# Wider rounding correction and f32 pre-round values in the quantisers of a two-layer kernel

### What does this kernel compute?

```python
def act_quant(x):
    scale = 127.0 / clip(max(abs(x), axis=-1, keepdims=True), 1e-05)
    return clip(round(x * scale), -128, 127) / scale

# layer 1, attention: bitlinear = rmsnorm, act_quant, times a ternary weight
q, k, v = bitlinear(x, nq, wq), bitlinear(x, nk, wk), bitlinear(x, nv, wv)
gk = bitlinear(bitlinear(x, ngk1, wgk1), ngk2, wgk2, bgk2)   # 1024 -> 16 -> 1024
o = gla_scan(q, k, v, log_sigmoid(gk) / 16) * silu(bitlinear(x, ng, wg))
x = layernorm(x + bitlinear(o, no, wo))

# layer 1, feed-forward (1024 -> 4096 -> 1024)
h = act_quant(x) @ w1q.T
h = silu(depthwise_conv1d(h, conv_w, conv_b))
x = layernorm(x + act_quant(h) @ w2q.T)
```

### Which lines change?

The scaled value before rounding is kept in an f32 buffer instead of a bf16 one: the existing `WF` in the attention, two new tiles `ZF` and `Z2F` in the feed-forward. The scale row `UB` that multiplies the hidden activations becomes f32. Behind the conversion, the comparisons with +0.5 and -0.5 become a ladder: with +-0.5 and +-1.5 in the input projections (four passes), with +-0.5 to +-9.5 in the 16-wide gate quantiser, the output quantiser and the last token's quantiser (twenty passes), and with +-0.5 to +-7.5 in the two feed-forward quantisers (sixteen passes). The number subtracted afterwards follows (2, 10 or 8 for 1). The output quantiser keeps the product with the norm weights from its maximum, where the kernel before made it a second time.

```diff
# input projections, 5 per block, two tiles each
-                    p1 = P.op(en, lambda v, tt=tt, Zb=Zb: v.tensor_mul(
-                        Zb[:], X2[:, tt, :], NB[:, 0:1024]),
-                        after=[d_nb, x2tok, vt, zb_free[tt]])
+                    p1 = P.op("v", lambda v, tt=tt, Zf=Zf: v.tensor_mul(
+                        Zf, X2[:, tt, :], NB[:, 0:1024]),
+                        after=[d_nb, x2tok, vt, wf_free])
...
-                    o3 = P.op("v", lambda v, Zb=Zb, Tb=Tb, Db=Db: v.tensor_sub(
-                        Db[:], Zb[:], Tb[:]), after=[half_toks[tt], vt])
+                    o3 = P.op("v", lambda v, Zf=Zf, Tb=Tb, Db=Db: v.tensor_sub(
+                        Db[:], Zf, Tb[:]), after=[half_toks[tt], vt])
                     o4 = P.op("v", lambda v, Tb=Tb, Db=Db: v.scalar_tensor_tensor(
                         Tb[:], Db[:], 0.5, Tb[:], ALU.is_ge, ALU.add), after=[o3])
+                    o4b = P.op("v", lambda v, Tb=Tb, Db=Db: v.scalar_tensor_tensor(
+                        Tb[:], Db[:], 1.5, Tb[:], ALU.is_ge, ALU.add), after=[o4])
                     o5 = P.op("v", lambda v, Tb=Tb, Db=Db: v.scalar_tensor_tensor(
-                        Tb[:], Db[:], -0.5, Tb[:], ALU.is_gt, ALU.add), after=[o4])
+                        Tb[:], Db[:], -0.5, Tb[:], ALU.is_gt, ALU.add), after=[o4b])
+                    o5b = P.op("v", lambda v, Tb=Tb, Db=Db: v.scalar_tensor_tensor(
+                        Tb[:], Db[:], -1.5, Tb[:], ALU.is_gt, ALU.add), after=[o5])
+                    wf_free = o5b
...
# output quantiser, 16 chunks, two halves each
                     w1 = P.op("v", lambda v, half=half: v.tensor_mul(
-                        QSz[:], OG[:, half * 1024:(half + 1) * 1024],
-                        NOB[:, half * 1024:(half + 1) * 1024]), after=[m6, vt, d_nob])
+                        WFf[:, half * 1024:(half + 1) * 1024],
+                        OG[:, half * 1024:(half + 1) * 1024],
+                        NOB[:, half * 1024:(half + 1) * 1024]),
+                        after=[m6, vt, d_nob, wf_free])
...
-                    y1 = P.op("v", lambda v, half=half, Zb=Zb: v.tensor_mul(
-                        Zb[:], OG[:, half * 1024:(half + 1) * 1024],
-                        NOB[:, half * 1024:(half + 1) * 1024]),
-                        after=[vt, w7, zb_free[half]])
...
-                    o4 = P.op("v", lambda v, Tb=Tb, Db=Db: v.scalar_tensor_tensor(
-                        Tb[:], Db[:], 0.5, Tb[:], ALU.is_ge, ALU.add), after=[o3])
-                    o5 = P.op("v", lambda v, Tb=Tb, Db=Db: v.scalar_tensor_tensor(
-                        Tb[:], Db[:], -0.5, Tb[:], ALU.is_gt, ALU.add), after=[o4])
+                    for k in range(10):
+                        oprev = P.op("v", lambda v, k=k, Tb=Tb, Db=Db:
+                                     v.scalar_tensor_tensor(
+                            Tb[:], Db[:], k + 0.5, Tb[:], ALU.is_ge, ALU.add),
+                            after=[oprev])
+                        oprev = P.op("v", lambda v, k=k, Tb=Tb, Db=Db:
+                                     v.scalar_tensor_tensor(
+                            Tb[:], Db[:], -k - 0.5, Tb[:], ALU.is_gt, ALU.add),
+                            after=[oprev])
...
# hidden activations (_act_quant_fm), 4 quarters, 16 pieces each
-        o4 = P.op("v", lambda v, QT=QT, QD=QD: v.scalar_tensor_tensor(
-            QT[:, 0:piece], QD[:, 0:piece], 0.5, QT[:, 0:piece], ALU.is_ge,
-            ALU.add), after=[o3])
-        o5 = P.op("v", lambda v, QT=QT, QD=QD: v.scalar_tensor_tensor(
-            QT[:, 0:piece], QD[:, 0:piece], -0.5, QT[:, 0:piece], ALU.is_gt,
-            ALU.add), after=[o4])
+        for k in range(8):
+            oprev = P.op("v", lambda v, k=k, QT=QT, QD=QD: v.scalar_tensor_tensor(
+                QT[:, 0:piece], QD[:, 0:piece], k + 0.5, QT[:, 0:piece],
+                ALU.is_ge, ALU.add), after=[oprev])
+            oprev = P.op("v", lambda v, k=k, QT=QT, QD=QD: v.scalar_tensor_tensor(
+                QT[:, 0:piece], QD[:, 0:piece], -k - 0.5, QT[:, 0:piece],
+                ALU.is_gt, ALU.add), after=[oprev])
...
# feed-forward input (_l1f_x3_s2), 4 quarters, 4 tiles each: the same ladder with range(8)
+    o3 = P.op("v", lambda v, Zf=Zf, Tb=Tb, Db=Db: v.tensor_sub(
+        Db[:], Zf[:], Tb[:]), after=[s1toks[tt], vt])
...
+        ZF = sb("b_zf", [128, 1024], F32, st_)
+        Z2F = sb("b_z2f", [128, 1024], F32, st_)
...
-        UB = sb("b_ub", [128, 1024], BF16, st_)
+        UB = sb("b_ub", [128, 1024], F32, st_)
```

More of the change, by code:

```diff
@@ L952, in stage_l1attn @@
         nb_free2 = [None, None]
+        wf_free = None
         zb_free = [None, None]
@@ L990, in stage_l1attn @@
             stt = c3
+            WFf = WF[:, :, :].rearrange("p c n -> p (c n)")
             for pi, (pnm, wnm, nnm, dout) in enumerate(NPROJ):
@@ L997, in stage_l1attn @@
                 for tt in range(2):
-                    en = "v"
                     Zb, Ib, Tb, Db = (QSz, QSi, QSt, QSd) if tt == 0 else (Q2z, Q2i, Q2t, Q2d)
+                    Zf = WFf[:, tt * 1024:(tt + 1) * 1024]
                     CLx = CL if tt == 0 else CL2
-                    p1 = P.op(en, lambda v, tt=tt, Zb=Zb: v.tensor_mul(
-                        Zb[:], X2[:, tt, :], NB[:, 0:1024]),
-                        after=[d_nb, x2tok, vt, zb_free[tt]])
+                    p1 = P.op("v", lambda v, tt=tt, Zf=Zf: v.tensor_mul(
+                        Zf, X2[:, tt, :], NB[:, 0:1024]),
+                        after=[d_nb, x2tok, vt, wf_free])
                     nb_free2[tt] = p1
-                    p2 = P.op("v", lambda v, Zb=Zb, CLx=CLx: v.reduce_max(
-                        CLx[:, 4:5], Zb[:], axis=AXX, apply_absolute_value=True),
+                    p2 = P.op("v", lambda v, Zf=Zf, CLx=CLx: v.reduce_max(
+                        CLx[:, 4:5], Zf, axis=AXX, apply_absolute_value=True),
                         after=[p1])
@@ L1019, in stage_l1attn @@
                     vt = p6
-                    q1 = P.op("s", lambda s, Zb=Zb, CLx=CLx: s.activation(
-                        Zb[:], Zb[:], AF.Identity, scale=CLx[:, 7:8]),
+                    q1 = P.op("s", lambda s, Zf=Zf, CLx=CLx: s.activation(
+                        Zf, Zf, AF.Identity, scale=CLx[:, 7:8]),
                         after=[p6, stt])
-                    o1 = P.op("s", lambda s, Zb=Zb, Ib=Ib: s.activation(
-                        Ib[:], Zb[:], AF.Identity), after=[q1])
+                    o1 = P.op("s", lambda s, Zf=Zf, Ib=Ib: s.activation(
+                        Ib[:], Zf, AF.Identity), after=[q1])
                     o2 = P.op("s", lambda s, Ib=Ib, Tb=Tb: s.activation(
@@ L1030, in stage_l1attn @@
                     Zb, Ib, Tb, Db = (QSz, QSi, QSt, QSd) if tt == 0 else (Q2z, Q2i, Q2t, Q2d)
+                    Zf = WFf[:, tt * 1024:(tt + 1) * 1024]
                     CLx = CL if tt == 0 else CL2
-                    o3 = P.op("v", lambda v, Zb=Zb, Tb=Tb, Db=Db: v.tensor_sub(
-                        Db[:], Zb[:], Tb[:]), after=[half_toks[tt], vt])
+                    o3 = P.op("v", lambda v, Zf=Zf, Tb=Tb, Db=Db: v.tensor_sub(
+                        Db[:], Zf, Tb[:]), after=[half_toks[tt], vt])
                     o4 = P.op("v", lambda v, Tb=Tb, Db=Db: v.scalar_tensor_tensor(
                         Tb[:], Db[:], 0.5, Tb[:], ALU.is_ge, ALU.add), after=[o3])
+                    o4b = P.op("v", lambda v, Tb=Tb, Db=Db: v.scalar_tensor_tensor(
+                        Tb[:], Db[:], 1.5, Tb[:], ALU.is_ge, ALU.add), after=[o4])
                     o5 = P.op("v", lambda v, Tb=Tb, Db=Db: v.scalar_tensor_tensor(
-                        Tb[:], Db[:], -0.5, Tb[:], ALU.is_gt, ALU.add), after=[o4])
+                        Tb[:], Db[:], -0.5, Tb[:], ALU.is_gt, ALU.add), after=[o4b])
+                    o5b = P.op("v", lambda v, Tb=Tb, Db=Db: v.scalar_tensor_tensor(
+                        Tb[:], Db[:], -1.5, Tb[:], ALU.is_gt, ALU.add), after=[o5])
+                    wf_free = o5b
                     q7 = P.op("v", lambda v, Zb=Zb, Tb=Tb, CLx=CLx: v.tensor_scalar(
-                        Zb[:], Tb[:], 1.0, CLx[:, 8:9], ALU.subtract, ALU.mult),
-                        after=[o5])
+                        Zb[:], Tb[:], 2.0, CLx[:, 8:9], ALU.subtract, ALU.mult),
+                        after=[o5b, zb_free[tt]])
                     vt = q7
@@ L1146, in stage_l1attn @@
                 r1 = P.op("v", lambda v, tt=tt: v.tensor_mul(
-                    QSz[:, 0:16], G1T[:, tt, :], NGK2[:]),
-                    after=[h4, d_ngk2, vt, zb_free[0]])
+                    WF[:, 1, 0:16], G1T[:, tt, :], NGK2[:]),
+                    after=[h4, d_ngk2, vt, wf_free])
                 r2 = P.op("v", lambda v: v.reduce_max(
-                    CL[:, 4:5], QSz[:, 0:16], axis=AXX, apply_absolute_value=True),
+                    CL[:, 4:5], WF[:, 1, 0:16], axis=AXX, apply_absolute_value=True),
                     after=[r1])
@@ L1162, in stage_l1attn @@
```

(145 more changed lines are left out.)

### What does the profiler show before the change?

One profiled execution on the slowest core, in us unless ns is written; L12 is line 12 of the kernel. 1 busy time (PEld: TensorE's weight loads), 2 busy tenths in 40 slices (PEclk: granted clock), 3 DMA queues, 4 the chain that ended last, 5 costly groups with the idle time before them and its releaser, 6 DMA issues.

```text
span 12104.1 us, 72317 instructions; the slowest of 8 cores (12048.4 to 12104.1 us)
## 1 busy us (share of the span) xinstructions
PE 5391.0 (45%) x22678; PEld 2586.8 (21%) x22678; DVE 3449.8 (29%) x5949; ACT 1836.6 (15%) x2558; POOL 385.5 (3%) x777
## 2 busy tenths in 40 slices
PE   1441004666666666666663333343433433324333
PEld 0111001222222222222222222222222222112112
DVE  3773222000000010000004344434434433453453
ACT  1222110000000000000003222122122123121121
POOL 0000010000000000000000000000000000000000
PEclk9665556788888878888886666666666666667656
DMA  3222442222222222222221011111111101011012
GB/s 108 79 73 80 131 135 63 40 42 42 45 43 42 42 39 45 43 42 45 43 38 56 37 63 65 45 47 65 61 38 59 71 27 34 26 31 56 25 31 78
DMA packets 169033, 656.66 MB, mean 54 GB/s; under 512 B 24704, under 2 KB 25104, under 8 KB 157264
## 3 DMA queue, kind: packets, MB, share of 16 engines
q0 software_dynamic: 80976, 257.01, 10.5%
q1 hardware_dynamic: 87680, 395.02, 9.7%
HBM read 794.50 MB, written 42.01 MB: 69 GB/s over the span
## 4 chain that ended last, share of the span: by engine, by line
PE 41%; DVE 25%; DMA 20%; issue 7%; ACT 5%; DVEq 1%; POOL 1%; ACTq 0%; POOLq 0%; SPq 0%
PE ps L831 17%; PE ps L783 5%; DMA f_wj<-h2R 4%; DMA f_wj<-h1R 4%; PE ps L1111 3%; PE ps L1751 2%; PE ps L868 2%; DMA f_wj<-w1R 2%; PE ps L1649 2%; PE ps L1278 2%; PE ps L1408 2%; DMA pre_in<-f1T 2%; DMA pre_in<-f2T 1%; PE ps L1092 1%; DMA b_wj<-q_f2T 1%
## 5 line engine op out<-in xcount | busy, mean ns | idle before, releaser
L831 PE MATMUL ps<-f_h,f_wj 128*128 128x512 bf16 x8192 | 2015.9, 412 | 1116.5 <-DMA f_wj<-h2R 558.4
L831 PEld LDWEIGHTS ps<-f_h,f_wj 128*128 128x128 bf16 x8192 | 855.1, 104 | 2277.3 <-issue 1468.5
L879 DVE SCALAR_TENSOR_TENSOR XA<-ps,SVEC,XA 128x512 f32<-128x512 f32 x32 | 24.0, 751 | 3494.0 <-PE ps L868 3492.3
L783 PE MATMUL ps<-f_h,f_wj 128*128 128x512 bf16 x2048 | 589.4, 459 | 523.5 <-DMA f_wj<-w1R 516.6
L842 ACT ACTIVATE f_h<-ps,f_sc 128x512 bf16<-128x512 f32 x256 | 175.9, 687 | 2907.3 <-PE ps L831 2895.1
L1751 PE MATMUL ps<-b_hc,b_wj 128*128 128x512 bf16 x1024 | 286.6, 450 | 490.9 <-DVE b_hc L1483 363.0
L783 PEld LDWEIGHTS ps<-f_h,f_wj 128*128 128x128 bf16 x2048 | 232.6, 114 | 879.9 <-issue 752.0
L1111 PE MATMUL ps<-a_wl,a_xqf 128*128 128x512 bf16 x1024 | 305.4, 471 | 147.9 <-DMA a_wl<-q_vwT 67.4
L803 DVE SCALAR_TENSOR_TENSOR f_h<-ps,f_sc,f_g 128x512 bf16<-128x512 f32 x128 | 96.1, 751 | 794.0 <-ACT f_g L793 787.3
L868 PE MATMUL ps<-f_h,f_wj 128*128 128x512 bf16 x1024 | 251.4, 411 | 137.6 <-DMA f_wj<-w3R 137.6
L543 PE MATMUL ps<-l_xk,l_wk 128*128 128x512 bf16 x256 | 104.1, 580 | 466.8 <-DVE l_xr L529 309.4
(11 more groups left out here) (350 smaller groups left out, 7428.7 us busy)
## 6 DMA issues: line engine op xcount, KB each, us to landing
f_wj<-h1R POOLq DMA_DIRECT2D x128, 512.0 KB, 6.5
f_wj<-h2R POOLq DMA_DIRECT2D x128, 512.0 KB, 6.4
a_wl<-q_owT SPq DMA_DIRECT2D x32, 2048.0 KB, 7.3
b_wj<-q_f2T SPq DMA_DIRECT2D x80, 512.0 KB, 4.7
pre_in<-f1T SPq DMA_DIRECT2D x64, 512.0 KB, 4.0
pre_in<-f2T SPq DMA_DIRECT2D x64, 512.0 KB, 3.7
a_wl<-q_vwT SPq DMA_DIRECT2D x16, 2048.0 KB, 7.6
a_wl<-q_gwT SPq DMA_DIRECT2D x16, 2048.0 KB, 7.4
```

The source lines that it names most:

```text
L783: t.matmul(PS[bank][:, :], wb[:, i, :], XB[:, i, s2 * 512:(s2 + 1) * 512], start=(i == 0), stop=(i == NC - 1)),
L831: off=off, SRC=SRC: t.matmul(PS[bank][:, :], wb[:, i2, :], SRC[:, i * 1024 + off:i * 1024 + off + 512], start=(i == 0), stop=(i == 31)),
```

### How fast was the old version?

| before | |
|---|---|
| time, median of 2 runs | 12,229.37 us (12,172.27 to 12,286.47) |
| the profiled execution's own time | 12,105.64 us |
| its span, slowest core | 12,104.1 us |
| PE busy (matmul) | 5,391.0 us, 45% |
| DVE busy | 3,449.8 us, 29% |
| ACT busy | 1,836.6 us, 15% |
| chain that ended last | PE 41%, DVE 25%, DMA 20%, issue 7%, ACT 5% |
| granted TensorE clock, mean | 0.702 (all cores 0.700 to 0.705) |

### Did it help?

The edit cost 21.8% of the run time.

The kernel after takes 14,781.36 us (median of 11 runs, 14,714.08 to 14,967.64) where the kernel before takes 12,225.12 us (median of 10 runs): it is slower, with a ratio of 1.218, 95% interval 1.2122 to 1.2239. The ratio leaves out runs in which one die ran at a lower clock, so it is not exactly the quotient of the two medians, which lie only 2,556 us apart. The slowest core's span in the profiled executions went from 12,104.1 to 14,712.8 us, 2,608.7 us more.

The account below looks back on a forecast made before the run. The second layer was taken as bound by waits alternating between TensorE and VectorE's quantising. 2,470 + 86 + 103 + 9 - 13 = 2,655 us on 12,229 us gave 14,884 us; likeliest 14,830 us, range 14,660 to 15,000 us.

Parts of the forecast that it names:

- The price of a pass: Each added 128x1024 pass on VectorE: 1.226 us busy plus about 0.106 us gap, 1.33 us; 1,856 passes cost 2,470 us.
- All of it on the path: In the second layer, VectorE's 71% idle time can't hide chained passes; hiding all would leave about 12,230 us.
- The small passes: 306 added small VectorE passes in the second layer, at 0.175 + 0.106 us each: 86 us.
- The f32 buffers: Second-layer VectorE: 128 subtractions and 64 multiplications add 103 us, 32 f32-writing multiplications 9 us; a dropped repeat saves 13 us.
- The sum: All VectorE terms in the second layer together: 2,655 us added to 12,229 us, giving 14,884 us.
- The clock, the step that failed: TensorE, less loaded, may be granted a somewhat higher clock; partly why the likeliest time was 14,830 us; no separate size.

### Why was the prediction right?

The main cause of the slowdown is the 1,856 added compare-and-add passes of 128x1024 on VectorE, at 1.33 us each, in chains for which TensorE waits: its waits for the quantisers rose by 2,665 us in all. With the f32 buffers kept and the ladders cut back to the two passes of before, the kernel took 12,277.88 us (ratio 1.013); with the ladders it took 14,781.36 us (ratio 1.218).

- **The price of a pass.** The prediction took 1.226 us busy and 0.106 us of gap from the two passes of the kernel before, for each of the 1,856 new ones. In the hidden activations' quantiser 896 passes were worth 1,196.3 us of TensorE's waiting, 1.335 us each. It held. The Trainium skill, VectorE: DVE Perf Modes, section "The TRN2 errata — SBUF-src ops pay a fixed extra latency per instruction", gives (N+151)/0.96 ns for an fp32 addition of two tensors; by it an estimate for 1,024 columns is 1.224 us. The traces agree, with 1.225 to 1.226 us for two-tensor operations with one f32 tensor, and the bf16 pass takes as long.
- **All of it on the path.** The prediction said that VectorE's 71% idle time could not hide the passes, since each depends on the one before and the matmuls wait for the last. It held. TensorE's wait for the hidden activations' quantiser rose from 363.0 to 1,589.6 us, and over all quantisers its waits rose by 2,665 us, 10 us more than the whole sum. The other side of it was tested: 1,856 such passes in layer 0, behind which nothing waits, added 2,273.7 us of work and changed the time by 0.3% (ratio 1.0032, interval 0.9966 to 1.0098).
- **The small passes.** 306 passes of 16 or 32 columns were priced at 0.281 us. Those of 16 columns (288) measured 0.175 us and 0.109 us of gap, and those of 32 columns (18) 0.192 us. TensorE waited 87 us longer for the two small quantisers, where 86 us was forecast. It held.
- **The f32 buffers.** Forecast were 103 us for slower operations, 9 us for multiplications that only write f32, and 13 us given back by a dropped multiplication, 99 us together. In the kernel with f32 buffers and two passes, VectorE was busy 97.8 us longer and TensorE waited 103 us longer for quantisers. One term was mis-sized: the 32 multiplications that only write f32 were put at half the price (9 us), and they took the full 1.226 us in place of 0.693 us, 17 us. That VectorE's 97.8 us come so near the forecast is in part luck, as another difference offsets it: 32 multiplications of 0.693 us were dropped, 22 us of VectorE's busy time, and the prediction took off 16.
- **The sum.** 2,655 us was worked out. The slowest core's span grew by 2,608.7 us: 1,534 of the 1,539 us in the feed-forward, 1,085 of the 1,117 us in the attention. The timed medians grew by 2,556 us. The base of 12,229 us was the median of two runs and stood 124 us above the profiled execution; the prediction lowered its likeliest time in part for that.
- **The clock, the step that failed.** The likeliest time (14,830 us) was put 54 us below the sum, in part because a less loaded TensorE "may be granted a somewhat higher clock". The mean granted clock fell instead, from 0.700 to 0.705 down to 0.668 to 0.673 across the cores; by stages it went from 0.76 to 0.77 in layer 0, from 0.63 to 0.61 in the attention and from 0.63 to 0.58 in the feed-forward. That the likeliest time came nearer to the measured 14,781 us than the sum did does not speak for this step. The matmuls in the attention did take 32 to 42 us less, by core, (1,331 to 1,341 us before, 1,296 to 1,301 us after), about the attention's missing 32 us. But they took as little (1,290 to 1,315 us) in the kernel with f32 buffers and two passes, whose TensorE waits only 103 us longer than before. So the longer waits are not what shortened them, and what did stays open.

The prediction was right because its unit price was read from the very same operation, in the same place of the chain, and then multiplied by a count from the diff. The one assumption that carried it, that nothing overlaps the ladders, could be read from TensorE's wait for the quantiser, 363.0 us in the kernel before.

### What carries over to other kernels?

Before adding an operation to an engine that is mostly idle, ask who waits for its result: here 1,856 passes, 2,274 us of VectorE work, cost about 2,480 us in one place (2,567 us less 87 us for the small passes added with them) and nothing that can be measured in another. Price it by the distance between starts on the chain, not by its busy time. Where a chain can't be shortened, take two independent chains in turn: in the output quantiser alone, the same operations in another order took about 120 us off.

### What did the runs show of the hardware that had not been expected?

Two compare-and-add passes of 128x1024 on VectorE, the second of which waits for the first, start 1.33 us apart. With the halves in turn, two passes that don't depend on each other start 1.135 us apart, although each is shown as busy for 1.22 us. A chained pass so pays 0.19 us for its dependence, of which only 0.106 us is seen as idle time; the rest is hidden in the overlap. The kernel after has such neighbours too: a scale multiplication of the hidden activations is shown as busy for 1.225 us, and the subtraction behind it, which belongs to another piece, starts 1.14 us after it. The Trainium skill, VectorE: DVE Perf Modes, section "The DRAIN you can't avoid", says of eight copies, with a semaphore after each or only after the last, that "the semaphore costs nothing extra here". The same section of the Trainium skill says that "A next op that is not held starts earlier". The run with the halves in turn agrees with that, by 1.135 us against a shown 1.22 us. No run here repeats the copies; compare-and-add passes that each wait for the one just before cost 0.19 us more than those whose predecessor is two back, and for them the measurement decides.

An f32 output alone makes a multiplication of two bf16 tensors of 128x1024 as slow (1.226 us against 0.693 us) as an f32 input does.
